# Linear attention: the low parts of the weights taken on GpSimd in instructions over 128x256

## The edit

Each piece of `weights_low` is cut into one instruction per weight block, 128x256 each: seven instructions a pair in place of three. The waits stay, and the semaphore is still counted up once a piece, by its last instruction.

```diff
                 def weights_low(g, h):
                     for piece, (blocks, src) in enumerate(W_PIECES):
                         e.wait_ge(cw_hi_done[g], h * 3 + piece + 1)
-                        e.tensor_tensor(cw_lo[g][:, blocks, :, :].rearrange("p w c n -> p (w c n)"), src(g),
-                                        cw_hi[g][:, blocks, :, :].rearrange("p w c n -> p (w c n)").bitcast(F32),
-                                        ALU.subtract).then_inc(cw_ready[g], 1)
+                        for i, w in enumerate(range(blocks.start, blocks.stop)):
+                            op = e.tensor_tensor(cw_lo[g][:, w, :, :].rearrange("p c n -> p (c n)"),
+                                                 src(g)[:, i * HALF_K * P:(i + 1) * HALF_K * P],
+                                                 cw_hi[g][:, w, :, :].rearrange("p c n -> p (c n)").bitcast(F32),
+                                                 ALU.subtract)
+                        op.then_inc(cw_ready[g], 1)
```

## The computation

```python
qkv = jax.nn.silu(hidden_states @ qkv_w.T)          # per head: q, k, v of 128 columns
# per block of 32 tokens, per head:
scores = jnp.einsum('bhnd,bhmd->bhnm', cq, ck) * diag_decay
intra = jnp.einsum('bhnm,bhmd->bhnd', scores, cv)
inter = jnp.einsum('bhnd,bhde->bhne', cq * q_decay, kv)
kv_next = kv * block_decay + jnp.einsum('bhnd,bhne->bhde', ck * k_decay, cv)
...
xf = xf * jax.lax.rsqrt(jnp.mean(xf * xf, axis=-1, keepdims=True) + EPS)
normed = norm_w * xf.astype(attn.dtype)
gate = jax.nn.sigmoid(hidden_states @ gate_w.T)
return gate * normed @ out_w.T
```

## The kernel as it stood

| | |
|---|---|
| median of 3 runs | 3020.83 us (3020.82 to 3025.27) |
| the profiled execution: time, span | 3028.52 us, 3026.7 us |
| TensorE busy, whole span | 2885.0 us (95%) |
| mean granted TensorE clock | 0.981 |
| 1562 to 2722 us (1160 us): TensorE busy | 1108.63 us |
| the same: VectorE, ScalarE, GpSimd busy | 844.98, 735.33, 630.51 us |
| L2017, GpSimd's low parts | 192 instructions, 293.0 us, mean 1539 ns |
| L1886, VectorE's low parts of the scores | 192 instructions, 202.9 us, mean 1083 ns |

### One profiled run, no edit

How to read it: one execution, slowest core, us unless ns; L and a number is a source line. 1 busy time by engine, 2 the same in 40 slices (tenths; PEclk the granted TensorE clock), 3 DMA queues, 4 the chain that set the end, 5 groups by cost and what they waited for, 6 DMA issues and landing times.

```text
span 3026.7 us, 61541 instructions
## 1 busy us (share of the span) xinstructions
PE 2885.0 (95%) x21852; PEld 2504.5 (83%) x21852; DVE 2119.3 (70%) x4128; ACT 1373.4 (45%) x2543; POOL 1854.5 (61%) x1798
## 2 busy tenths in 40 slices
PE   7999999999799999999999899999999999999898
PEld 6888888888599998989997688888888888887786
DVE  4676666766667777767776677777777777777656
ACT  3444444544322222222221566666676666666322
POOL 7777777777777777777772555555555555553000
PEclk9999999999899999999999899999999999999899
DMA  3121111110133333322321111111111111110111
GB/s 97 39 45 24 23 44 38 44 17 10 42 97 91 87 84 87 86 81 80 89 74 40 42 49 42 48 45 45 42 49 42 49 45 45 43 47 18 53 52 36
DMA packets 173494, 159.61 MB, mean 53 GB/s; under 512 B 53168, under 2 KB 137264, under 8 KB 173328
## 3 DMA queue, kind: packets, MB, share of 16 engines
q1 hardware_dynamic: 117552, 91.06, 10.1%
q10 hardware_dynamic: 15552, 56.63, 5.4%
q0 software_dynamic: 40224, 9.60, 4.0%
HBM read 150.50 MB, written 6.68 MB: 52 GB/s over the span
## 4 chain that ended last, share of the span: by engine, by line
PE 86%; DVE 9%; issue 2%; ACT 2%; DMA 0%; DVEq 0%; SPq 0%; ACTq 0%
PE bank L401 22%; PE bank L403 21%; PE bank L402 21%; PE bank L970 18%; PE bank L562 2%; DVE rounded_c L1886 2%; DVE bf_code L1226 1%; DVE acc L1145 1%; PE bank L1518 1%; DVE plain_c L1895 1%; DVE plain_c L1827 1%; ACT plain_c L1708 1%; DVE stats L246 1%; PE bank L319 1%; DVE plain_code L1236 0%
## 5 line engine op out<-in xcount | busy, mean ns | idle before, releaser
L789 POOL DMA_INDIRECT gathered_rows<-in_codebook_dram,codes_at x1232 | 1221.1, 991 | 377.0 <-issue 375.2
L970 PEld LDWEIGHTS bank<-bf_code 128*128 128x128 bf16 x10560 | 594.0, 98 | 23.8 <-issue 20.0
L970 PE MATMUL bank<-bf_code 128*128 128x128 bf16 x10560 | 602.8, 220 | 10.5 <-DVE bf_code L1226 10.5
L401 PE MATMUL bank<-rounded_c 128*128 128x512 f32 (+3 forms) x1152 | 422.4, 367 | 41.3 <-DVE plain_c L1827 32.1
L2017 POOL TENSOR_TENSOR rounded_c<-plain_c,rounded_c 128x512 fp32r<-128x512 f32 (+2 forms) x192 | 293.0, 1539 | 236.1 <-ACT rounded_c L1666 236.1
L403 PE MATMUL bank<-rounded_c 128*128 128x512 f32 (+3 forms) x1152 | 417.1, 362 | 0.0
L402 PE MATMUL bank<-rounded_c 128*128 128x512 f32 (+3 forms) x1152 | 416.9, 362 | 0.0
L401 PEld LDWEIGHTS bank<-rounded_c 128*128 128x128 f32 x1152 | 218.0, 189 | 93.6 <-DVE plain_c L1827 36.4
L401 PE MATMUL bank<-rounded_a 128*128 128x512 f32 (+3 forms) x768 | 275.8, 359 | 10.8 <-DVE rounded_a L733 8.3
L1097 ACT ACTIVATE fp_code<-plain_code,row_shift 128x1024 f16<-128x1024 int32 x110 | 126.1, 1147 | 349.3 <-DVE bf_code L1226 280.9
L402 PE MATMUL bank<-rounded_a 128*128 128x512 f32 (+3 forms) x768 | 268.4, 349 | 0.0
(11 more groups left out here) (158 smaller groups left out, 5884.8 us busy)
## 6 DMA issues: line engine op xcount, KB each, us to landing
plain_code<-in_picked_rows_dram ACTq DMA_DIRECT2D x108, 512.0 KB
plain_c<-in_qkv_w_dram SPq DMA_DIRECT2D x96, 256.0 KB, 3.0
gathered_rows<-in_codebook_dram,codes_at POOLq DMA_INDIRECT x1232
plain_a<-in_w_q_dram SPq DMA_DIRECT2D x8, 1024.0 KB, 5.4
plain_a<-in_w_o_dram SPq DMA_DIRECT2D x8, 1024.0 KB, 5.5
plain_c<-in_gate_w_dram SPq DMA_DIRECT2D x32, 256.0 KB, 3.1
plain_c<-in_decay_dram SPq DMA_DIRECT2D x32, 256.0 KB, 2.6
plain_c<-in_out_w_dram SPq DMA_DIRECT2D x32, 256.0 KB, 2.5
```

What stands on the lines that cost most here:

```text
L401: e.matmul(out_ap, l_hi, r_hi, start=start, stop=False, skip_group_check=read_between)
L789: e.indirect_dma_start(gathered_rows[0:m, t % 2, k, c * CODE:(c + 1) * CODE], None, codebook, bass.IndirectOffsetOnAxis(ap=codes_at[0:m, t ...
L970: op = e.matmul(banks[G_BANK + q % PICK_RING][:, g * P:(g + 1) * P], row_hot[:, q // 2 % 2, b, at:at + P], part[:, b, :], start=(b == 0 an ...
```

## Expected

TensorE was taken to set the pace, waiting 1.07 us a head for `add_output`. Saving some 1.0 us over 28 to 30 heads gave up to 28 us; less a little for later VectorE work, 2997 us, range 2986 to 3024.

## Measured

New time over old: 0.9907, so faster.

The kernel after takes 2993.05 us (median of 4 runs, 2990.30 to 2998.36) against 3020.82 us before (median of 4 runs): a ratio of 0.9907, 95% interval 0.9889 to 0.9924, or 27.8 us less. GpSimd's low parts are L2018 in this kernel, its square sum L2033; VectorE's and TensorE's lines keep their numbers.

A forecast was written before the change was run, and what follows sets the result against it.

The forecast's parts named there:

- acts on no wait of TensorE directly: In the linear attention, TensorE waits chiefly for VectorE's `add_output`, 29.9 us; for GpSimd's low parts only once, 1.8 us.
- GpSimd's added work: Four GpSimd instructions of 0.754 us replace one of 2.42: about 0.6 us more a half head, with microseconds to spare.
- VectorE's pair of subtractions: L1886's two subtractions before the late `add_output` take turns with GpSimd; shorter turns save some 1.0 us a head.
- the boundary near 2102.28 us: End of GpSimd's second piece, where the first subtraction would start, running to 2102.89, with `add_output` ending near 2104.9.
- such a miss: VectorE's request just misses a boundary between GpSimd pieces: a turn of 0.75 us is lost and 6 us remain.
- Its way to the other side: GpSimd keeps its turn, VectorE's pair starts 0.6 us later, kernel takes 3038 us; slower by over 0.2% given 0.13.
- The small loss: Later VectorE work meets GpSimd's pushed-back square sum; a little, not sized separately, was taken off the gain.

## Looking back

### Why the prediction was right, and where a step was off

The main cause is this. In each head, two VectorE subtractions with both operands in SBUF stood between GpSimd's turns, the first behind one instruction over 128x1024 and the second behind the square sum, and `add_output`, for which TensorE waits, stood behind both. Cutting that one instruction in four made the two turns that VectorE has to wait for shorter: the pair went from 3.07 to 2.26 us, TensorE's wait for `add_output` from 29.9 to 7.4 us over some 29 heads, and the stretch of the heads, from the first to the last `add_output` of the profiled execution, from 1091.3 to 1067.3 us. With only that instruction cut the heads took 1067.9 us and the kernel 3001.18; with all the others cut and that one whole, 1090.4 and 3024.62 us, no faster than before. With nothing cut and the square sum moved behind the copy of the decays, so that only one long turn of GpSimd stood in the way, the heads took 1059.0 us and the kernel 2991.71.

Point by point:

- The prediction said that the change acts on no wait of TensorE directly and that GpSimd's added work costs nothing. Right, though the added work was more than it said: it put that at 0.6 us a half head, and GpSimd's low parts went from 295.6 to 359.8 us over 64 half heads, 1.0 us each, waits for VectorE included. TensorE's wait for them went only from 1.8 to 2.2 us.
- It said that the time is to be found in VectorE's pair of subtractions, which takes turns with GpSimd by whole instructions. Right, and shown: with the instruction over 1024 cut into halves of 512, the pair came 0.20 us after the second half had begun and took 3.21 us, no better than with the instruction whole; with the square sum moved away and nothing cut, the second subtraction fell from 1637 to 545 ns.
- It said that the first subtraction would slip in at the boundary near 2102.28 us, 1.51 us after the first piece's start. That step failed: it took the pieces to follow each other at their mean of 0.754 us, but they start 0.70 us apart, so the third began 1.40 us after the first and the subtraction, which came after 1.44 us, missed it by 0.04 us and waited for a third piece.
- It priced such a miss at 6 us of gain left. That was mis-sized. After the miss the wait of a head still fell by 0.8 of 1.07 us, 24.0 us over the heads, because what follows is shorter than its records: the second subtraction's record begins at 2120.23 us and `add_output` at 2121.24, while the forecast had charged 0.61 us for each subtraction and 0.75 us for the piece between them. From the end of the third piece (2119.02 + 0.74 = 2119.76) to the end of the second subtraction (2120.23 + 1.09 = 2121.32) went 1.56 us in place of the 1.97 us charged.
- The two errors, one in the place of the boundary and one in the price of a miss, pulled against each other: from the first piece's start to the end of `add_output` it forecast 2104.9 - 2100.77 = 4.1 us, it took 2121.92 - 2117.62 = 4.3 us, and it had been 5.1 us. So the forecast of 2997 us came near the measured 2993.05 partly by luck: the sum held and two of its parts did not.
- Its way to the other side, GpSimd keeping its turn through back-to-back pieces, did not come: the first subtraction went in ahead of the fourth piece, whose record grew from 0.74 to 1.19 us.
- The small loss that it took off for later VectorE work did come (L1899 from 0.68 to 1.17 us where it meets the delayed square sum) but cost nothing that TensorE waits for.
- Of the 27.8 us between the medians, 27.8 - 24.0 = 3.8 us are more than the heads gained, and were not forecast. No run shows where they come from. The profiled executions differ ahead of the heads: the first `add_output` came at 1735.3 us before and at 1725.9 us after, where the granted clock from 1640 to 1740 us was 0.85 and 0.93. But over all six kernels this start, 1724.4 to 1735.3 us, follows neither the gain nor that clock: it came earliest, at 1724.4 us, in the kernel with halves of 512, which gained nothing and had a clock of 0.86, and at 1733.3 us in the one with the square sum moved, which gained most.

The Trainium skill, page "SBUF — State Buffer", sections "SBUF: two separate sides" and "Who interferes with whom", states that VectorE and GpSimd share a port pair under an exclusive lock: of a VectorE instruction with two SBUF inputs and a GpSimd instruction that reads SBUF, the one that starts first has the pair for the whole instruction. It also states that a VectorE instruction with at most one SBUF input, outside the two-port modes, does not contend with GpSimd. The trace agrees: the first subtraction took 1516 ns beside GpSimd before the change, while `add_output`, with one operand in PSUM, had a median of 680 ns before and 678 after, never more than 690, also where it lay inside GpSimd's square sum (in the kernel after one begins at 2121.24 us and takes 0.68 us, in a square sum from 2120.87 to 2122.47). The Trainium skill, page "Perfetto Trace Analysis", section "Optimizing Scalar/DVE Operations", advises for ScalarE and VectorE that breaking up instructions may let work be done sooner where these engines are not saturated but cause bubbles on others. Here the instructions were GpSimd's, and of the four in a head that the change cuts it held for one: when that was cut in four, not when it was cut in two.

### What to carry to other kernels

Where GpSimd and VectorE both work from SBUF to SBUF, look at a VectorE instruction whose record is two or three times its usual length, and ask what GpSimd was doing and what it does next: the wait is for whole instructions, and a second subtraction pays for the next one in GpSimd's queue. Cutting helped here only for the instruction that stood in front of a waited-for result, and only where a boundary fell soon after the request; taking the next GpSimd instruction out of the way, which costs no added work, took away all of the wait (TensorE's 29.9 us for `add_output`), and the kernel took 2991.71 us.

### What the runs showed of the hardware

- An instruction's record holds its wait for the other engine, and once let in it finishes sooner than its usual length: the fourth piece showed 1.19 us where an undisturbed one shows 0.74, and the subtraction over 384 showed 1.09 us, of which 0.45 us (2121.32 - 2120.87) lay behind the recorded start of the square sum, against 0.545 us undisturbed.
- Back-to-back instructions of GpSimd over 256 start 0.70 us apart, less than their record of 0.74 us; over 512, 1.24 us apart with records of 1.30 us. Where four pieces of 256 followed one another, a waiting VectorE instruction got in between two of them: the pair took 2.26 us in 28 of the 31 heads in which it occurs, and 3.07 or 3.08 us in 28 of 31 with the piece whole.
- Finer is not steadily better: one piece of 1024 left a pair of 3.07 us, two of 512 one of 3.21, four of 256 one of 2.26.
